# Clearing the stacks on other engines, expert products ahead of routing, scales out of an output loop, and additions a tile later

### Which function is being tuned?

```python
# L0 attention (L2's is the same with projections, a band of 64 and a gate): 8 channels a head
qk = einsum('bhdq,bhdl->bhql', q, k) * scale; ret = einsum('bhql,bhdl->bhdq', softmax(qk), v)
# L1 attention (the large one): 16 heads of 16 over all 2048 tokens
q, k, v = fq_sym(q, -1), fq_sym(k, -1), fq_sym(v, 2)         # whole numbers times a scale
attn = fq_unsigned(softmax(einsum('bhqd,bhkd->bhqk', q, k)))
out = einsum('bhqk,bhkd->bhqd', attn, v).reshape(B, N, C) @ Wp + bp
# L1 and L3 feed-forward: experts, top 2 of 4 (of 8, and a shared one)
w, i = top_k(softmax(x @ gate), 2); y = sum_e comb[:, e] * (act(x @ up_e) @ down_e)
# L2 feed-forward: quantised linear layers;  h = silu(linear(x, w1)) * linear(x, w2); y = linear(h, w3)
# L3 attention
out = einsum('bvn,bnm->bvm', V, sigmoid(einsum('bdn,bdm->bnm', Q, K) / sqrt(dk)))
```

### What was edited?

- Channel attentions: ScalarE clears rows 0 to 95 of the key stacks, two before the norm's square roots and two after them; GpSimd clears those rows of the query stacks, the last two between tiles, and writes the rows of ones as pairs of bf16. VectorE starts with the norm.
- Experts: products with the first weights run for three (or two) tiles of 128 hidden rows before TensorE turns the routing weights; the product that spreads routing weights has a semaphore of its own. Turned tokens and routing use other PSUM banks, and the gate's weights are loaded first.
- Large attention: VectorE adds the two halves of the sums, inverts them and scales a head's outputs as it copies them from PSUM, all in the loop of steps. The scales of v go into the rows of Wp, and the product with a diagonal matrix is gone.
- Output loops of the large attention and of the quantised feed-forward have four PSUM banks instead of two; the latter's additions, and those of the sigmoid attention, come a tile later. The sigmoid attention's context is turned a tile ahead.

```diff
         q_stack, k_stack = self.stacks[t % N_STACK]
         if n == 0:
+            if t < N_STACK:
+                e.wait_ge(s.ones_set, t + 1)
             e.wait_ge(self.max_in_sem(t), DMA * (t // N_STACK + 1))
         for a in range(2):
...
 
 
-    def set_keys(self, e, i):
-        k, s = self.stacks[i][1], self.s
-        e.memset(k.bitcast(F32), 0.0).then_inc(s.k_set, 1)
-        e.wait_ge(s.k_set, 2 * i + 1)
...
 
     def vector(self, e):
+        self.ln.vector(e, self.x_arrives)
         self.begin_vector(e)
-        self.set_keys(e, 0)
-        self.set_keys(e, 1)
-        self.ln.vector(e, self.x_arrives)
-        self.set_keys(e, 2)
-        self.set_keys(e, 3)
         for g in STEPS:
             t, n = divmod(g, PER_TILE)
...
 
+    def clear_keys(self, e, i):
+
+        e.activation(self.stacks[i][1][0:MAX_ROW].bitcast(F32),
+                     self.kit.ident[0:MAX_ROW].unsqueeze(1).to_broadcast([MAX_ROW, NH8, P]), ACT.Copy,
+                     scale=0.0).then_inc(self.s.k_set, 1)
+
     def scalar(self, e):
+        e.wait_ge(self.kit.load.ident, DMA)
+        self.clear_keys(e, 0)
+        self.clear_keys(e, 1)
+        self.ln.scalar(e)
         self.begin_scalar(e)
-        self.ln.scalar(e)
+        self.clear_keys(e, 2)
+        self.clear_keys(e, 3)
         for g in STEPS:
...
 
-    def set_queries(self, e, i):
-        e.memset(self.stacks[i][0].bitcast(F32), 0.0).then_inc(self.s.pool_set, 1)
-
-    Q_SET = (N_VT + 1, N_VT + 2, N_VT + 8, N_VT + 9)
-    ONES_SET = N_VT + 7
+    def clear_queries(self, e, i):
+        e.memset(self.stacks[i][0][0:MAX_ROW].bitcast(F32), 0.0).then_inc(self.s.q_set, 1)
+
+    def set_ones(self, e, i):
+        e.memset(self.stacks[i][1][MAX_ROW:MAX_ROW + 3].bitcast(F32), TWO_ONES).then_inc(self.s.ones_set, 1)
 
     def split(self, e, t, side, src):
...
             e.memset(v, 0.0).then_inc(s.pool_set, 1)
-        self.set_queries(e, 0)
-        self.set_queries(e, 1)
+        self.clear_queries(e, 0)
+        self.clear_queries(e, 1)
         e.memset(self.ones_m, 0.0).then_inc(s.pool_set, 1)
-        e.wait_ge(s.pool_set, N_VT + 3)
+        e.wait_ge(s.pool_set, N_VT + 1)
         for i in range(4):
             e.memset(self.ones_m[:, i, i * HD8:(i + 1) * HD8], 1.0).then_inc(s.pool_set, 1)
-        self.set_queries(e, 2)
-        self.set_queries(e, 3)
+        e.wait_ge(s.q_set, 2)
         for g in STEPS:
             for kind, t, phase in self.table[g]:
                 if kind == "load":
                     self.load_gpsimd(e, t, phase)
+                    if phase == 1 and t < N_STACK:
+                        e.wait_ge(s.split, 8 * (t + 1))
+                        self.set_ones(e, t)
+                        e.wait_ge(s.ones_set, t + 1)
+                        if t + 2 < N_STACK:
+                            self.clear_queries(e, t + 2)
+                            e.wait_ge(s.q_set, t + 3)
 
 
...
             if t < N_STACK:
-                e.wait_ge(s.pool_set, self.Q_SET[i])
-                e.wait_ge(s.k_set, 2 * (i + 1))
+                e.wait_ge((s.q_set, s.k_set)[side], t + 1)
             else:
                 e.wait_ge(s.turned_scores, NH8 * (t - N_STACK + 1))
...
                              start=ch == 0, stop=ch == 1)
         m.then_inc(s.logits, 1)
+
+    def turn_weights(self, e):
+        s, kit = self.s, self.kit
         e.wait_ge(s.route, self.SPLIT)
...
         self.yT = sbuf(f"{tag}_yT", [P, DC, N_TOK])
         self.ln = Norm(kit, src, self.y, self.s.steps, self.s.roots)
-        self.turned = Turned(kit, self.y, self.yT, self.s.turns, self.s.copies_a, self.s.copies_v, affine)
+        self.turned = Turned(kit, self.y, self.yT, self.s.turns, self.s.copies_a, self.s.copies_v, affine, shift=6)
         self.hT = [sbuf(f"{tag}_hT{i}", [P, self.n_tiles, BANK]) for i in range(2)]
         self.act_buf = [sbuf(f"{tag}_act{i}", [P, BANK]) for i in range(3)]
...
 
     def sync(self, e):
+        if self.route:
+            e.dma_start(self.route.gate_w, self.gate_view).then_inc(self.s.wg_in, DMA)
         for buf, view in self.loads:
             e.dma_start(buf, view).then_inc(self.s.w_in, DMA)
         if self.route:
-            e.dma_start(self.route.gate_w, self.gate_view).then_inc(self.s.wg_in, DMA)
             self.route.sync(e)
...
         return self.kit.bank(idx % n * self.n_ups + w)
 
-    def up(self, e, b):
+    def up(self, e, b, tiles):
         s, again = self.s, 6 // self.n_ups
-        for i in range(self.n_tiles):
+        for i in tiles:
             idx, r = b * self.n_tiles + i, self.rows[i]
-            for w in range(self.n_ups):
+            for w in range(len(self.ups)):
                 o = self.up_bank(idx, w)[0:r, :]
                 if idx >= again:
                     e.wait_ge(self.up_read[w], idx - again + 1)
-                if w < len(self.ups):
-                    for ch in range(DC):
-                        m = e.matmul(o, self.ups[w][:, ch, i * P:i * P + r], self.yT[:, ch, b * BANK:(b + 1) * BANK],
-                                     start=ch == 0, stop=ch == DC - 1)
-                else:
-                    m = e.matmul(o, self.route.selector[:, i * P:i * P + r],
-                                 self.route.combT[:, b * BANK:(b + 1) * BANK], start=True, stop=True)
+                for ch in range(DC):
+                    m = e.matmul(o, self.ups[w][:, ch, i * P:i * P + r], self.yT[:, ch, b * BANK:(b + 1) * BANK],
+                                 start=ch == 0, stop=ch == DC - 1)
                 m.then_inc(s.fed, 1)
+
+    def select(self, e, b, i):
+
+        idx, r, w, again = b * self.n_tiles + i, self.rows[i], self.n_ups - 1, 6 // self.n_ups
+        if idx >= again:
+            e.wait_ge(self.up_read[w], idx - again + 1)
+        e.matmul(self.up_bank(idx, w)[0:r, :], self.route.selector[:, i * P:i * P + r],
+                 self.route.combT[:, b * BANK:(b + 1) * BANK], start=True, stop=True).then_inc(self.s.selected, 1)
 
     def down(self, e, b):
...
-            e.wait_ge(s.selected, 1)
         self.turned.wait_block(e, NBLK - 1)
         self.wait_weights(e)
+        early = 0
+        if self.route:
+            early = 6 // self.n_ups
+            self.up(e, 0, range(early))
+            self.route.turn_weights(e)
+            e.wait_ge(s.comb, NT // 8)
+            e.wait_ge(s.selector, 1)
         for b in range(NBLK + 1):
             if b < NBLK:
-                self.up(e, b)
+                for i in range(self.n_tiles):
+                    if b > 0 or i >= early:
+                        self.up(e, b, [i])
+                    if self.route:
+                        self.select(e, b, i)
             if b >= 1:
                 self.down(e, b - 1)
...
                                  self.ctxT[:, k, b * BANK:(b + 1) * BANK], start=k == 0, stop=k == 1)
                 m.then_inc(s.v_mm, 1)
-            e.wait_ge(s.v_step, 7 * ch + 6)
-            e.matmul(kit.bank(4 * ch)[:, 0:P], kit.ones, self.diag, start=True, stop=True).then_inc(s.v_mm, 1)
         for t in range(NT):
             if t == 0:
-                e.wait_ge(s.v_step, 7)
-            if t == 4:
-                e.wait_ge(s.v_step, 14)
+                e.wait_ge(s.v_step, 11)
...
             e.wait_ge(s.turns, NBLK * DC + n + 1)
             e.tensor_copy(self.y_turn.place(n), kit.bank(n)).then_inc(s.copies_v, 1)
+        self.wait_weights(e)
         for ch in range(DC):
-            v, sv, n = self.vT[:, ch, :], self.sv, 7 * ch
+            v, sv, n = self.vT[:, ch, :], self.sv, 6 * ch
...
             e.tensor_scalar(self.vTi[:, ch, :], v, -ROUND, None, ALU.add).then_inc(s.v_step, 1)
-            if ch:
-                e.wait_ge(s.v_mm, 5 * ch)
-            e.tensor_scalar(self.diag, kit.ident, sv[:, ch:ch + 1], None, ALU.mult).then_inc(s.v_step, 1)
-            e.wait_ge(s.v_mm, 5 * (ch + 1))
-            e.tensor_copy(self.sv_row[:, ch * P:(ch + 1) * P], kit.bank(4 * ch)[:, 0:P]).then_inc(s.v_step, 1)
+            e.tensor_scalar(self.wp[:, ch, :], self.wp[:, ch, :], sv[:, ch:ch + 1], None, ALU.mult).then_inc(s.v_step, 1)
         for t in range(1, NT, 2):
             e.wait_ge(s.v_turn, t + 1)
...
                     self.largest(e, n - 1)
+                if b >= 2 and LATE <= n < n_steps + LATE and self.STEPS[n - LATE][1] == NT - 1:
+                    (self.total, self.one_over)[b - 2](e, self.STEPS[n - LATE][0])
                 if b == 0 and n > LATE and self.STEPS[n - LATE - 1][1] == NT - 1:
-                    self.copy_raw(e, self.STEPS[n - LATE - 1][0])
+                    self.scale_raw(e, self.STEPS[n - LATE - 1][0])
 
     def maximum(self, e, n, b):
         s, u = self.s, NBLK * n + b
@@ -1492,11 +1515,23 @@
         e.wait_ge(s.maximum, NBLK * (n + 1))
         e.tensor_reduce(m[:, 4:5], m[:, 0:4], AX.X, ALU.max).then_inc(s.top, 1)
 
-    def copy_raw(self, e, h):
+    def total(self, e, h):
+        s, sums = self.s, self.sums
```

(138 more changed lines are left out.)

### What did one profiled run look like?

The page is one execution under the profiler, slowest core; times in us unless marked ns, Lnnn a source line. Parts: engine busy times, 40 slices in busy tenths (PEclk is TensorE's granted clock), DMA queues, the critical chain, the costliest instruction groups (busy, mean ns, idle before and its releaser), DMA issues.

```text
span 3125.5 us, 52509 instructions
## 1 busy us (share of the span) xinstructions
PE 2679.0 (86%) x19778; PEld 1616.0 (52%) x19778; DVE 2011.2 (64%) x4390; ACT 1498.3 (48%) x2980; POOL 1013.5 (32%) x1086
## 2 busy tenths in 40 slices
PE   3999896499999999669999998883999945569999
PEld 1555454345555555336666665552676722244556
DVE  8888414799999999465555556356555577443221
ACT  1555311299999999246666665210333336221110
POOL 4220000578888888212323233011111114000000
PEclk9999998899999999689999998895999977879999
DMA  4332000055666665130000001002323210020000
GB/s 114 74 73 50 32 0 19 6 107 117 118 116 119 116 119 112 25 130 1 1 1 1 1 1 40 1 9 46 60 54 59 39 52 1 1 79 0 7 7 14
DMA packets 376540, 150.30 MB, mean 48 GB/s; under 512 B 282688, under 2 KB 370880, under 8 KB 375296
## 3 DMA queue, kind: packets, MB, share of 16 engines
q1 hardware_dynamic: 376288, 146.95, 22.4%
HBM read 58.03 MB, written 15.47 MB: 24 GB/s over the span
## 4 chain that ended last, share of the span: by engine, by line
PE 65%; DVE 14%; DMA 7%; ACT 5%; POOL 3%; issue 3%; SPq 2%; POOLq 0%; DVEq 0%; ACTq 0%
PE psum L974 11%; PE psum L1742 7%; PE psum L1375 7%; PE psum L990 6%; PE psum L1383 5%; PE psum L298 4%; PE psum L1785 3%; PE psum L1734 3%; ACT l_probs_i L1540 3%; PE psum L279 2%; PE psum L1396 2%; DVE l_nmax L348 2%; PE psum L1775 2%; DMA l_max_dram<-l_nmaxt 2%; PE psum L262 2%
## 5 line engine op out<-in xcount | busy, mean ns | idle before, releaser
L1488 DVE TENSOR_REDUCE l_mx<-psum 128x1 f32<-128x512 f32 x1024 | 628.8, 673 | 18.8 <-PE psum L1375 18.7
L1540 ACT ACTIVATE l_probs_i<-psum,l_mx,l_sq 128x1024 uint8<-128x1024 f32 x512 | 611.3, 1200 | 7.6 <-PE psum L1383 6.5
L1641 POOL CAST l_probs_t<-l_probs_x 128x2048 bf16<-128x2048 uint8 x256 | 484.0, 1891 | 43.4 <-DMA l_probs_x<-l_probs_i 30.0
L422 ACT ACTIVATE l_probs<-psum 128x512 f32<-128x512 f32 (+1 forms) x512 | 250.9, 541 | 382.6 <-PE psum L282 217.8
L348 DVE TENSOR_REDUCE l_nmax<-psum 128x2 f32<-128x512 f32 (+1 forms) x512 | 293.2, 613 | 127.7 <-PE psum L265 100.4
L1396 PEld LDWEIGHTS psum<-l_v_nat,l_probs_t 128*128 128x128 bf16 x4096 | 239.8, 97 | 184.0 <-POOL l_probs_t L1641 13.3
L974 PE MATMUL psum<-l_yT,l_up 128*128 128x512 f32 (+2 forms) x640 | 287.3, 596 | 1.7 <-issue 0.9
L1886 ACT ACTIVATE l_swapped<-psum,l_cols 64x512 f32<-64x512 f32 x256 | 174.8, 683 | 207.9 <-PE psum L1742 204.7
L1396 PE MATMUL psum<-l_v_nat,l_probs_t 128*128 128x16 bf16 x4096 | 244.8, 170 | 7.8 <-POOL l_probs_t L1641 7.8
L1828 DVE SCALAR_TENSOR_TENSOR l_by_cos<-psum,l_cols,l_rope 128x512 f32<-128x512 f32 x128 | 96.1, 751 | 226.3 <-ACT l_swapped L1886 182.2
L1375 PE MATMUL psum<-l_stack0k,l_stack0q 128*128 128x512 bf16 x512 | 200.2, 392 | 14.2 <-DMA l_stack0k<-l_kT 13.9
(11 more groups left out here) (350 smaller groups left out, 4815.8 us busy)
## 6 DMA issues: line engine op xcount, KB each, us to landing
l_q_stack<-l_parts_dram SPq DMA_DIRECT2D x192, 64.0 KB
l_k_stack<-l_parts_dram SPq DMA_DIRECT2D x192, 64.0 KB
l_probs_x<-l_probs_i SPq DMA_TRANSPOSE x256, 2.8
l_parts_dram<-l_parts0q SPq DMA_DIRECT2D x16, 192.0 KB, 2.0
l_parts_dram<-l_parts0k SPq DMA_DIRECT2D x16, 192.0 KB, 4.5
l_parts_dram<-l_parts1q SPq DMA_DIRECT2D x16, 192.0 KB, 2.0
l_parts_dram<-l_parts1k SPq DMA_DIRECT2D x16, 192.0 KB, 4.6
x_res<-x SPq DMA_DIRECT2D x4, 512.0 KB, 5.9
```

The lines of the kernel that those rows point to most:

```text
L1488: e.tensor_reduce(self.mx[:, n % 4, b:b + 1], self.kit.bank(u % MAX_RING), AX.X, ALU.max).then_inc(s.maximum, 1)
L1540: e.activation(self.probs_i[n % RING][:, half * HALF:(half + 1) * HALF], self.kit.bank(3 + 2 * (u % 2), 2), ACT.Exp, bias=self.mx[:, n % 4 ...
L1641: e.tensor_copy(self.probs_t[n % RING].rearrange("p (c two) n -> p c two n", two=2), pairs).then_inc(s.whole, 1)
```

### How fast was the old version?

| what | value |
|---|---|
| time, median of 3 (range) | 3131.38 us (3121.92 to 3132.18) |
| profiled execution, its time and its span | 3127.32 us, 3125.5 us |
| mean granted TensorE clock | 0.933 |
| busy: TensorE, VectorE, ScalarE, GpSimd | 2679.0, 2011.2, 1498.3, 1013.5 us |
| first channel attention: to the first scores, and after | 48, 277 us |
| large attention: before its steps, its steps, after | 131, 672, 38 us |
| second channel attention: to its second tile's load, and after | 47, 384 us |
| sigmoid attention, from its first products | 72 us |
| start of the last stage, the rest of it | 46, 306 us |

### Did it help?

Faster: a run takes 3.8% less time than it did.

The changed kernel takes 3011.76 us in the median (3004.8 to 3016.43), against 3131.14 us for the kernel before in the same comparison: a ratio of 0.9623, 95% interval 0.9595 to 0.9651. Its profiled execution has a span of 3006.6 us and a mean granted clock of 0.944.

A forecast was written before the change was run, and what follows sets the result against it. Nine stages run one after another behind barriers, so savings on a stage's own chain add up: 39 + 28 + 7 - 3 + 17 + 15 + 6 + 7 = 116 off 3131, about 3016 us, between 2992 and 3046.

The forecast's parts named there:

- Large attention's output loop: Large attention: with the scales out of the output loop TensorE is alone there and its clock rises after some tiles, -28 us.
- Additions in the loop of steps: Large attention: two small VectorE operations a head inside the loop, where VectorE is busy for 643 of 672 us, cost +3 us.
- First channel attention: Key stacks leave VectorE: norm starts about 10 us earlier, first row maxima about 21 us earlier, stack transfers still in time.
- the stack transfers hold back the first attention (10 less): First channel attention: named case in which late stack transfers make the total saving 10 us smaller.
- Experts of layer 3: Expert products placed under the routing arithmetic hide two products of 3.44 us each, -7 us.
- Second channel attention: Key stacks leave VectorE; SyncE's chain of stores sets the pace and gains about 18 us.
- products of the values: Large attention: without the turned diagonal, the second half of the value products no longer waits for the first half's scales, -7 us.
- quantised feed-forward: Bit-linear FFN: with the addition a tile later and four banks, the 2.80 us tile becomes TensorE's, -17 us.
- sigmoid attention: Sigmoid attention: the 1.06 us of waiting a tile go, -15 us.
- experts of layer 1: Expert products placed under the routing arithmetic hide three products of 1.72 us, -6 us.
- The prediction's way to a slower kernel: Large attention's steps: waits let TensorE run dry after each head, half clock for a fifth of 672 us, +134 us; slower 0.02.

### Why was the prediction right, and what was off in it?

The forecast of 3016 us, from 2992 to 3046, held: 3011.76 us was measured. Most of the time, 75 of 119 us, came from three output loops in which TensorE had waited for VectorE at every tile. The biggest part, 36.5 of 119 us, came from the large attention's: its tile took 3.70 us with the products at half clock and takes 1.09 us, mostly at the full one. Four parts of the sum were off by 8 us or more, two up (8.5 and 8.6 us) and two down (12.2 and 10.0), and nearly cancelled. That the sum came within 5 us of the measured time is luck.

- **Large attention's output loop, forecast 28 us, measured 36.5.** The prediction was that TensorE, alone in the loop, runs without waits and its clock rises. That was right, and the term too small: at full clock 16 tiles were put at about 21 us, and some 7 us were allowed for a slow start; with its slow start the loop takes 20.3 us, as the clock rises after the first tile (products of 1.71 us, then 0.91). The prediction ascribed the gain to the scales leaving the loop. That isn't needed. With one scaling a tile put back, four PSUM banks and the addition two tiles behind the scaling, the loop took 51.3 us and the kernel 3023.6 us; with the addition three tiles behind, and the same VectorE work, 23.4 us and 2993.7 us. Before the change it took 56.8. The cause was the order, in which the next tile's scaling stood behind an addition that waited for TensorE's newest product.
- **Additions in the loop of steps, forecast -3 us, measured -15.2.** This was the step that failed: adding and inverting a head's sums, "two small VectorE operations", were put at some 0.2 us a head, and VectorE's neighbour was left out. The addition of two SBUF inputs took 1.25 us in the median and 0.17 us at the least. In eleven heads of 16 it began while GpSimd's cast of 1.9 us ran and ended within 0.05 us of the cast's end; in the other five it took 0.17 or 0.18 us. With a reduction over one input in its place, 15 heads' steps took 592.7 us instead of 604.2; with both operations left out 589.1 us, and before the change 590.0. The Trainium skill has the rule, in "SBUF — State Buffer", section "Who interferes with whom": a VectorE instruction with two SBUF inputs contends with a GpSimd instruction that reads SBUF, whichever starts second waits for the first to end, and a reduction never contends on this chip. By this rule the addition costs up to a cast's 1.9 us. The trace agrees, with 1.76 us at the most, and so do the reductions, none over 0.50 us. That VectorE was full (643 of 672 us) was read rightly, and so the stall went into the kernel's time almost whole: the 15 additions between the first and the last copy take 14.7 us together, and at 0.17 us each would take 2.6, which makes 12.1 of the 14.2 us.
- **First channel attention, forecast 21 us, measured 11.0.** The prediction had the first row maxima 21 us earlier, and the stack loads still in time although SyncE's chain of stores and loads would gain only 11 us. The maxima did come 17 us earlier (32.3 against 49.3 us), but SyncE held back the rest. It waits for one store before it issues the next, and the transfer of the first tile's maxima stands behind the third tile's stores and loads: ready at 47 us, it left at 52.8 us, and TensorE waited 7.6 us for it. With both stores of a tile issued together the maxima left at 46.9 us and the attention gained 9.5 us more. The prediction had named this case, "the stack transfers hold back the first attention (10 less)", and it came. It also had GpSimd idle there, which it isn't: it was busy for 27.5 of the first 48 us before, and is for 28.3 of the first 32 now.
- **Experts of layer 3, forecast 7 us, measured 15.6.** The two hidden tiles were priced at 3.44 us each, but in the trace before the first ran at a lower clock and took 5.61 us. From the end of the routing arithmetic to the third tile's products it took 12.3 us and takes 2.7, so hiding both gave 9.6 us. The routing logits started 3.1 us sooner after the last addition, as they no longer wait for the gate's weights behind the large ones (in the trace before they start as that transfer lands, at 2791.6 us), and took 10.6 us instead of 13.6. This last part isn't the change's for certain: in one of five other kernels with the same code there they took 13.7 us.
- **Second channel attention, forecast 18 us, measured 16.9.** The number held, the reason wasn't borne out: SyncE's chain of stores was to set the pace. With both stores of a tile issued together this attention took 480.6 us against 481.5. The gain is there when the first row maxima start (15.6 us earlier, counted from the experts' last blocks before it), and the pace of 22 us a tile afterwards is the same before and after. What sets the start and the pace stays open.
- **The other parts** came within 5 us: products of the values 9.5 (7), quantised feed-forward 19.1 (17), sigmoid attention 19.4 (15), experts of layer 1 6.1 (6). In the two output loops among them, what VectorE adds to the chain once a tile was multiplied by about 16 tiles, and held. No run takes these parts of the change apart; their gains are read from the traces before and after.

The prediction's way to a slower kernel was a clock loss in the steps. It didn't come: the granted clock from the first row maxima to near the end of the steps is 0.99.

### What carries over to other kernels?

In a software pipeline look at each engine's instruction order before its amount of work: an instruction that waits for the newest product must not stand before the one that feeds the next, and moving it one tile later gave 28 us here without a single operation less. So the sums and scales could have stayed out of the full loop of steps altogether: with them behind it and the later addition, 15 heads' steps and the output loop took 615.4 us together, against 624.5 in the changed kernel. Before a small operation is put into a full loop, ask which neighbour runs beside it; if that is GpSimd reading SBUF, choose a form with one SBUF input. And when an engine at the start of a stage is relieved, follow the next chain, here SyncE's stores, through its own waits: it decides how much of the gain arrives.

### What did the runs show of the hardware?

- The clock of TensorE stayed at its lower level through a loop of 49 us in which it had work for 36.8 us and stood still for 0.85 us at every tile (granted 0.52). It rose after one or two tiles where the same work came without waits (0.87 over 21 us). Before the change, though, the quantised feed-forward's loop had it at the upper level (1.00) with TensorE busy for 21.0 of 37 us. Why one loop stays low and the other high wasn't settled.
- A VectorE addition of two SBUF inputs, 128x16 in f32, took 0.17 us, but where a GpSimd cast had begun 0.17 us or more before it, it ended 0.03 to 0.05 us after that cast, and took up to 1.76 us; a reduction of one input beside the same casts took 0.21 to 0.50 us.
- The records of small operations differ between kernels without a known reason: the inversion and the scaled copy behind the reduction were recorded at up to 0.54 and 0.71 us, where the changed kernel has them at 0.24 and 0.41. The plain copy took at most 0.43 us before the change, and 0.42 to 0.63 in the two kernels with the scales back in the output loop. The cause stays open.
